# First queries' transfers over three queues, and block 1's normalisation placed elsewhere in the start

### What does this kernel compute?

```python
x = x + 0.5 * ffn(layernorm(x))        # ffn: real(ifft(fft(x) @ w)) + bias
x = x + attn(layernorm(x))
x = x + 0.5 * ffn(layernorm(x))

def attn(x):
    latent = x @ Wc_down                        # 128 -> 64
    q = (latent @ Wq_up).reshape(4, 1024, 16, 8)
    k, v = split(latent @ Wkv_up)               # 8 each, shared by all heads
    att = softmax(causal(q @ k.T / sqrt(8)))
    return (att @ v).reshape(4, 1024, 128) @ Wc_proj
```

### Which lines change?

The filler matmuls ahead of block 0's z2T go from 24 to 4, those ahead of kT from 20 to 16. Block 1's ln2b moves ahead of block 0's kT; its z2T leaves the start and becomes the planner's, whose chain for block 1 begins at time 0 with z2T and not at 0.7 with q. The three direct copies of query part 0 go from ScalarE's queue to GpSimd's, with a semaphore of their own (`q_first`); one of SyncE's two copies of part 2 goes to ScalarE.

```diff
--- before.py
+++ after.py
@@ -126,9 +126,9 @@
     out = [("do", "ln1a", 0), ("do", "ln1b", 0), ("do", "ln1a", 1)]
     out += [("job", "zT", 0), ("post", "zT", 0), ("do", "ln1b", 1), ("fill", 10), ("job", "ffn", 0), ("job", "zT", 1), ("post", "zT", 1)]
     out += [("fill", 6), ("job", "ffn", 1), ("post", "ffn", 0), ("do", "ln2a", 0), ("do", "ln2b", 0)]
-    out += [("fill", 24), ("job", "z2T", 0), ("post", "z2T", 0), ("post", "ffn", 1), ("do", "ln2a", 1)]
-    out += [("fill", 8), ("job", "q", 0), ("post", "q", 0), ("job", "kv", 0), ("post", "kv", 0), ("fill", 20)]
-    out += [("job", "kT", 0), ("post", "kT", 0), ("do", "ln2b", 1), ("job", "z2T", 1), ("post", "z2T", 1)]
+    out += [("fill", 4), ("job", "z2T", 0), ("post", "z2T", 0), ("post", "ffn", 1), ("do", "ln2a", 1)]
+    out += [("fill", 8), ("job", "q", 0), ("post", "q", 0), ("job", "kv", 0), ("post", "kv", 0), ("do", "ln2b", 1)]
+    out += [("fill", 16), ("job", "kT", 0), ("post", "kT", 0)]
     return out
 
 
@@ -375,7 +375,7 @@
     def build(self):
 
         self.at(0.0, lambda: self.load(0))
-        self.chain(PRO_STEPS[7:], 1, self.pro_finished, .7)
+        self.chain(PRO_STEPS[6:], 1, self.pro_finished, 0.0)
         while True:
             self.start_pro()
             due = [e for e in self.events if e[0] <= self.pe]
@@ -505,7 +505,7 @@
                                          for name in ("z_ready", "mv_ready", "rstd_ready"))
         xb_ready, x2_ready, x2b_ready = sem("xb_ready"), sem("x2_ready"), sem("x2b_ready")
         q1_ready, q2_ready, q_ready = sem("q1_ready"), sem("q2_ready"), sem("q_ready")
-        q2_first, q1_first = sem("q2_first"), sem("q1_first")
+        q2_first, q_first = sem("q2_first"), sem("q_first")
         kc_ready, k_ready, v_ready = sem("kc_ready"), sem("k_ready"), sem("v_ready")
         misc_free = [sem(f"misc_free{m}") for m in range(2)]
         misc_act = [sem(f"misc_act{m}") for m in range(2)]
@@ -594,7 +594,7 @@
                 load_x(j)
             for a, made in ((1, q2_first), (2, q_ready)):
                 sp.wait_ge(made, seen(made) if a == 1 else 1)
-                for b in range(PARTS if a == 1 else 2):
+                for b in range(PARTS if a == 1 else 1):
                     row = HD * (PARTS * b + a)
                     sp.dma_start(q_sb[row:row + HD, 0, 0, :, :], q_parts[0][0:GH * HD, a, :]
                                  ).then_inc(q_direct, 16)
@@ -707,7 +707,8 @@
                 queries, at = q_sb[0:ROWS, slot, tb // TILES, :, :], P * (tb % TILES)
                 if t == 0:
                     if u == 0:
-                        pe.wait_ge(q_direct, 16 * PARTS * PARTS)
+                        pe.wait_ge(q_first, 16 * PARTS)
+                        pe.wait_ge(q_direct, 16 * PARTS * (PARTS - 1))
                     else:
                         pe.wait_ge(q_loaded[slot][0], 16 * (u // SLOTS) + (16 if slot else 0))
                     pe.wait_ge(k_ready, 2 * b + 1)
@@ -813,15 +814,9 @@
                     if key >= 2:
                         act.wait_ge(q_stored, 16 * PARTS * key)
                     if key == 2:
-                        act.wait_ge(q_direct, 16 * PARTS * PARTS)
-                    ins = copy(q_parts[m][:, 0, :], bank_[:, :])
-                    ins.then_inc(q1_ready, 1)
-                    if key == 0:
-                        act.wait_ge(q1_ready, 1)
-                        for b in range(PARTS):
-                            row = HD * PARTS * b
-                            nc.scalar.dma_start(q_sb[row:row + HD, 0, 0, :, :], q_parts[0][0:GH * HD, 0, :]
-                                                ).then_inc(q_direct, 16)
+                        act.wait_ge(q_first, 16 * PARTS)
+                        act.wait_ge(q_direct, 16 * PARTS * (PARTS - 1))
+                    copy(q_parts[m][:, 0, :], bank_[:, :]).then_inc(q1_ready, 1)
                 elif name == "kv":
                     if key == 0:
                         act.wait_ge(ones_ready, 1)
@@ -831,9 +826,10 @@
                     dot(v_ready)
                     if key == 0:
                         act.wait_ge(q_ready, 1)
-                        row = HD * (PARTS * 2 + 2)
-                        nc.scalar.dma_start(q_sb[row:row + HD, 0, 0, :, :], q_parts[0][0:GH * HD, 2, :]
-                                            ).then_inc(q_direct, 16)
+                        for b in (1, 2):
+                            row = HD * (PARTS * b + 2)
+                            nc.scalar.dma_start(q_sb[row:row + HD, 0, 0, :, :], q_parts[0][0:GH * HD, 2, :]
+                                                ).then_inc(q_direct, 16)
                 elif name == "kT":
                     copy(k_sb[0:ROWS, key // 2, BLK * (key % 2):BLK * (key % 2 + 1)],
                          bank_[:, :].bitcast(bf16)[0:ROWS, 0:BLK]).then_inc(k_ready, 1)
@@ -1120,6 +1116,11 @@
                 if item[0] not in ("do", "post"):
                     continue
                 _, name, j = item
+                if item == ("post", "q", 0):
+                    pool.wait_ge(q1_ready, 1)
+                    for b in range(PARTS):
+                        row = HD * PARTS * b
+                        g.dma_start(q_sb[row:row + HD, 0, 0, :, :], q_parts[0][0:GH * HD, 0, :]).then_inc(q_first, 16)
                 if name == "sel":
                     continue
                 m = side(name, j)
```

### What did one profiled run look like?

One profiled execution on the slowest core, in us unless ns is written; L12 is line 12 of the kernel. 1 busy time (PEld: TensorE's weight loads), 2 busy tenths in 40 slices (PEclk: granted clock), 3 DMA queues, 4 the chain that ended last, 5 costly groups with the idle time before them and its releaser, 6 DMA issues.

```text
span 594.3 us, 12838 instructions
## 1 busy us (share of the span) xinstructions
PE 569.4 (96%) x5065; PEld 320.6 (54%) x5065; DVE 458.8 (77%) x1073; ACT 384.4 (65%) x834; POOL 90.3 (15%) x200
## 2 busy tenths in 40 slices
PE   7678999999999999999999999999999999999997
PEld 6555564545554555545465555555554645454347
DVE  2457799887889899888889999888888988885102
ACT  2323427566777686776777776867676775767961
POOL 5402131100011311210202123100002020100101
PEclk8878799999999999999999999999999999999999
DMA  6011110010000010011000110111010100000000
GB/s 186 6 63 66 81 50 2 20 51 9 35 15 29 29 60 3 24 51 37 22 21 25 40 44 3 39 50 41 4 40 4 40 3 19 3 2 2 18 2 19
DMA packets 16975, 18.65 MB, mean 31 GB/s; under 512 B 2427, under 2 KB 14555, under 8 KB 16915
## 3 DMA queue, kind: packets, MB, share of 16 engines
q1 hardware_dynamic: 16243, 17.47, 8.9%
q10 hardware_dynamic: 672, 0.36, 0.2%
HBM read 11.90 MB, written 5.24 MB: 29 GB/s over the span
## 4 chain that ended last, share of the span: by engine, by line
PE 81%; ACT 7%; DVE 4%; DMA 4%; issue 2%; SPq 1%; POOL 1%; POOLq 0%; ACTq 0%
PE o_ps L771 23%; PE st L745 21%; PE s1p L721 20%; PE st L749 5%; PE s1p L724 4%; ACT probs L865 4%; PE misc L652 3%; DVE mx_pair L1018 2%; ACT z L847 2%; PE misc L647 1%; DMA q_sb<-q_parts_dram 1%; DMA wkv<-in_w_kv 1%; PE misc L682 1%; DMA q_parts_dram<-q_parts 1%; PE st L757 1%
## 5 line engine op out<-in xcount | busy, mean ns | idle before, releaser
L865 ACT ACTIVATE probs<-st 128x512 f32<-128x512 f32 (+2 forms) x640 | 311.3, 563 | 137.7 <-PE st L749 83.4
L1018 DVE TENSOR_REDUCE mx_pair<-s1p 128x1 f32<-128x512 f32 (+3 forms) x432 | 260.5, 661 | 43.1 <-PE s1p L721 24.7
L721 PE MATMUL s1p<-k_sb,q_sb 72*128 72x512 bf16 (+3 forms) x768 | 226.5, 331 | 3.5 <-issue 2.6
L745 PE MATMUL st<-q_sb,k_sb 75*128 75x512 bf16 (+3 forms) x768 | 224.0, 330 | 4.3 <-ACT probs L865 2.3
L771 PE MATMUL o_ps<-probs,v_sb 128*32 128x512 f32 (+3 forms) x1536 | 144.8, 495 | 0.0
L1018 DVE TENSOR_REDUCE mx<-s1p 128x2 f32<-128x256 f32 (+2 forms) x192 | 104.9, 593 | 25.9 <-PE s1p L724 25.1
L721 PEld LDWEIGHTS s1p<-k_sb,q_sb 72*128 72x128 bf16 x768 | 74.7, 100 | 80.0 <-DVE mx_pair L1018 24.3
L745 PEld LDWEIGHTS st<-q_sb,k_sb 75*128 75x128 bf16 x768 | 74.3, 98 | 69.9 <-ACT probs L865 27.4
L749 PE MATMUL st<-causal,ident 128*128 128x128 bf16 x512 | 102.3, 222 | 0.0
L724 PE MATMUL s1p<-ident,causal 128*128 128x128 bf16 x512 | 101.5, 222 | 0.0
L771 PEld LDWEIGHTS o_ps<-probs,v_sb 128*32 128x32 f32 x1536 | 40.2, 109 | 65.7 <-issue 57.2
(11 more groups left out here) (107 smaller groups left out, 307.0 us busy)
## 6 DMA issues: line engine op xcount, KB each, us to landing
q_sb<-q_parts_dram SPq DMA_DIRECT2D x31, 288.0 KB
q_parts_dram<-q_parts SPq DMA_DIRECT2D x24, 128.0 KB
x_sb<-in_x SPq DMA_DIRECT2D x8, 256.0 KB, 4.5
out<-out_sb SPq DMA_DIRECT2D x8, 256.0 KB, 2.3
q_sb<-mT SPq DMA_DIRECT2D x14, 24.0 KB
const<-in_consts SPq DMA_DIRECT2D x1, 320.0 KB, 5.0
q_sb<-q_parts SPq DMA_DIRECT2D x5, 32.0 KB
q_sb<-q_parts ACTq DMA_DIRECT2D x4, 32.0 KB
```

The lines of the kernel that those rows point to most:

```text
L721: last = mm(ps[:, e * width:(e + 1) * width], queries[:, h0 + e, at:at + P], k_sb[0:ROWS, b, lo:lo + width], start=True, stop=not diagonal)
L745: last = mm(ps[:, e * w:(e + 1) * w], k_sb[0:ROWS_MAX, b, P * ki:P * ki + P], q_sb[0:ROWS_MAX, slot, c, h0 + e, first:BLK], start=True, st ...
L865: nc.scalar.activation(probs[:, s % PROBS, h0:h0 + per, 0:w], st[n % 3][:, 0:per * w].rearrange("p (e w) -> p e w", e=per), ACT.Exp, scale ...
L1018: v.tensor_reduce(dst, s1p[n % 3][:, 0:heads * width].rearrange("p (e w) -> p e w", e=heads), axis=AX.X, op=ALU.max, negate=True).then_inc ...
```

### How fast was the old version?

| | before |
|---|---|
| time, median of 3 | 595.55 us |
| profiled execution, its time | 596.07 us |
| its span | 594.3 us |
| granted TensorE clock, mean | 0.98 |
| PE busy | 569.4 us (96%) |
| DVE busy | 458.8 us (77%) |
| ACT busy | 384.4 us (65%) |
| POOL busy | 90.3 us (15%) |
| PE in the chain that ended last | 81% |
| DMA in that chain | 4% |

### Faster or slower?

New time over old: 1.0073, so slower.

The change makes the kernel slower: 600.27 us (median of 8 runs, 598.63 to 603.37) against 595.95 us (8 runs), ratio 1.0073 with a 95% interval of 1.005 to 1.0096. The profiled execution took 600.56 us at a span of 598.8 us (before: 596.07 and 594.3). Ratios are of fast runs alone: in the experiment with the placement alone, one run of ten (606.83 us) was in a slower state and is left out.

What follows compares the result with a forecast made beforehand. Where the change acts, TensorE was taken as bound by transfers, not its own work. Block 0's store moves up 1.1 + 0.76 = 1.9 us, mostly not reaching the end: 595.55 - 1.5 = 594.0 us, range 591.0 to 596.6.

Steps and rivals of the forecast that it cites:

- Queries 1.9 us earlier: At the start, fewer fills (1.1 us) and one SyncE copy less (0.76 us) move block 0's store and unit 1's load up.
- GpSimd's copies not late: At the start, GpSimd's three copies, behind its own statistics work, should land about when the last others land.
- Block 0's keys come earlier too: At the start, ScalarE loses three issues (2.70 us), so block 0's keys come earlier, though block 1's normalisation precedes their copy.
- With the maxima out of the way their load can go about 1.5 us earlier: Block 1's queries after unit 1's first half: store up some 0.5 us, load about 1.5 us, maxima gone at 49.02.
- The wait that was to stay at 2.59 us: TensorE's standstill for block 1's queries, to 56.47 before, stays about 2.59 us, as does the low clock behind it.
- All later work only shifts: After the wait for block 1's queries, all work is TensorE at over 90% and only shifts; no separate size given.
- The prediction's rival: Block 1's queries, behind score tiles, come 1.5 us later; standstill grows to 6 us, time 597.0 us; chance of slower 0.16.

Runs made afterwards that it cites:

- the placement alone: Kernel before with only block 1's ln2b ahead of block 0's kT and its z2T left to the planner: 598.12 us against 596.70 us, ratio 1.0038.

### Why was the prediction wrong?

The prediction said 594.0 us, 1.5 us faster; measured were 600.27 us against 595.95 us, ratio 1.0073 (1.005 to 1.0096).

**The main cause.** Leaving block 1's z2T (the transposes of its second normalisation) to the planner changed the order of everything that it plans up to the first chunks, and each engine works strictly in that order. Unit 0's row of maxima (the transposed maxima of its scores, 12 KB, which sweep 2 needs and behind which SyncE issues the load of unit 0's second half) came to stand behind more score tiles of unit 1, which waited for their own load, with block 1's key transposes and block 2's statistics now in between: it was split at 44.17 us and issued at 50.47 us, 6.3 us later, against 2.1 us before. With z2T in its new place but the old order behind it the kernel took 596.45 us (ratio 1.001, 0.9988 to 1.0033), 3.8 us less than the changed one. With only the row's three items moved ahead of block 1's key transposes, and all else as changed, it took 597.95 us (1.0024, 0.9995 to 1.0054), 2.3 us less. The placement alone, on the kernel before, already lost about 2.3 us (ratio 1.0038, 1.0007 to 1.007). The whole change loses 4.3 us although its other two parts gain by themselves, so the parts don't add up; part of the gap can be noise, and what else makes it isn't shown.

**Queries 1.9 us earlier: right, 1.8 us.** The prediction took 1.1 us from 20 fewer fills and 0.76 us from one issue less on SyncE. Both profiles reach those fills at the same time, 22.31 us, and from there SyncE's first copy came 0.92 us sooner (27.08 in place of 28.00) and its copies took 0.89 us less. The store was issued at 30.06 us in place of 31.86, and unit 1's load landed 1.8 us sooner. With queues and fills changed and the placement undone the kernel took 594.64 us against 596.70 us (ratio 0.9972, 0.995 to 0.9994): this part is worth about 2 us. The Trainium skill, page "DMA: Bandwidth & Descriptors", section "Issuing engines are not separate DMA queues", says that transfers of all issuing engines share the same 16 DMA engines, so that several issuers save only the time of issuing. The trace agrees: SyncE's direct copies went from 3.82 to 2.93 us, and the store behind them took 5.41 us, as before (5.40).

**GpSimd's copies not late: right.** They were issued from 26.70 to 28.56 us and TensorE's first score tile waited for the keys (31.86 us), not for them.

**"Block 0's keys come earlier too": wrong, at no cost to the sum.** Their transposes came sooner (28.76 us in place of 30.90), but ScalarE's copy stood behind block 1's normalisation, which now started at 29.75 us and took 1.65 us, so the keys were ready at 31.86 us, as before (31.90). With queues and fills changed and the placement undone they were ready at 30.53 us.

**"With the maxima out of the way their load can go about 1.5 us earlier": the step that failed.** It took unit 0's row of maxima, issued at 49.02 us, as out of the way by then, and the load of unit 0's second half behind it as free to move up. Block 1's store did come earlier (40.49 us, 1.3 us sooner where 0.5 was forecast), but the row came 1.45 us later, and the load behind it too (51.29 in place of 49.83). The wait that was to stay at 2.59 us shrank to 1.66 us, not because the data came sooner but because TensorE got there later (55.74 us in place of 53.88). Putting that load ahead of the row in SyncE's order gained nothing (600.26 us): the row then took 6.4 us behind the load, and TensorE waited 4.18 us for it.

**"All later work only shifts": wrong.** Block 2's store came at 77.80 us in place of 75.78, so a load of 288 KB that waits for it was issued 2.3 us ahead of unit 0's second row of maxima, where it had been 3.3 us. The row took 5.35 us in place of 3.75, and TensorE waited 1.88 us in place of 0.28. By the second chunk (a chunk is one unit's half in sweep 2) the kernel was 2.6 us behind, and the order of the items from there on is that of before.

**The prediction's rival: right side, wrong mechanism.** It let block 1's queries come late behind the score tiles and gave 597.0 us. They came early. Only a smaller part, the 1.8 us between 594.64 us (placement undone) and 596.45 us (z2T behind the tiles, the order of before), can be put down to z2T behind the tiles and block 1's early normalisation together, and the intervals of the two just overlap.

**The rest of the profiled 4.5 us goes with the clock.** The 30th chunk was taken 2.95 us late, the end came 4.5 us late: from 545 to 555 us the granted clock was 0.83, before 1.00, in the same order of work. Profiles of other kernels, with the old order and the new, show this step of 1.5 us or not, so it isn't the change's alone.

### What carries over to other kernels?

When a planner gives every engine a fixed order, a moved step is a new plan: compare the two orders item by item, above all the small items that release large ones (here a row of 12 KB), before pricing the move itself. Measure for each such item the time from ready to issued, not only whether its producers got faster. And price the parts of a change apart, and then together: here two parts gained about 2 us by themselves, the third lost about 2.3 us by itself, and all three together lost 4.3 us.

### What did the runs show of the hardware?

The start differs from run to run by 2 us in the same instructions. In the changed kernel and in the one with the load ahead of the row, which have the same work up to there, the first store was issued at 30.06 and 32.13 us; from 12 to 16 us the granted clock was 0.90 and then 1.00 in the one and 0.50 in the other. The Trainium skill, page "TensorE: Matmul & The Clock Gate", section "What's actually happening", says that the number of matmuls at the low clock in the beginning varies between runs of one kernel; the two profiles agree. This spread makes a single profile blind to differences under about 2 us unless times are taken from a common event, as from the first store to the second chunk: 88.7 us before, 93.0 after, 88.0 with the placement undone.

The clock also fell late in the run. The windows (busy time of PE, PEld, DVE, ACT, POOL, then the clock, DMA share and GB/s) after:

```profile
545.00:550.00 5.00, 3.85 (x16) 0.97 (x19) 2.89 (x6) 4.78 (x10) 0.00 (x0) 0.83 0.01 2
550.00:555.00 5.00, 4.88 (x32) 1.83 (x25) 1.04 (x5) 2.42 (x5) 0.00 (x0) 0.83 0.01 3
```

Before, the same work 2.95 us earlier had TensorE busy for 3.95 us from 540 to 545 us and the clock stayed at 1.00 throughout. Five of the eight profiles show the fall (30th chunk to end 52.9 to 53.1 us) and three don't (51.4 us); the kernel of before with only the fills cut is among the five. What decides it was not tried.

A row of 12 KB isn't short behind a load: it took 3.75 us when issued 3.3 us behind it, 5.35 us at 2.3 us, and 6.4 us to its use at 0.8 us. In all eight profiles the score tile that waits for unit 0's second row started 7.0 to 7.7 us after the load ahead of it was issued, and such a load alone took 6.5 us (unit 1's). That points to the load's issue as what sets when the row is there; a row moved ahead of that load would test it, and it wasn't tried.
